# A graph-attention kernel's setup: first tiles prepared by VectorE, operand rows filled without DRAM, one scaling table made in the first pair

**Profiler page.** How to read it: one execution, slowest core, us unless ns; L and a number is a source line. 1 busy time by engine, 2 the same in 40 slices (tenths; PEclk the granted TensorE clock), 3 DMA queues, 4 the chain that set the end, 5 groups by cost and what they waited for, 6 DMA issues and landing times.

```text
span 1686.7 us, 37942 instructions
## 1 busy us (share of the span) xinstructions
PE 1421.6 (84%) x13278; PEld 606.3 (36%) x13278; DVE 1548.7 (92%) x1570; ACT 1490.4 (88%) x1542; POOL 915.0 (54%) x673
## 2 busy tenths in 40 slices
PE   5888888888888888888888888888888885799997
PEld 3222222222222222222222222222222234799997
DVE  4999999999999999999999999999999988777865
ACT  2999999999999999999999999999999985768874
POOL 3666666666666667666666676666666743000000
PEclk8799999999999999999999999999999998899998
DMA  5011111111111211111112111111121101988774
GB/s 169 28 52 51 53 52 52 53 52 53 57 50 52 76 50 50 51 52 51 50 51 75 50 50 51 51 51 50 51 75 50 50 27 28 364 273 316 274 274 145
DMA packets 50135, 147.83 MB, mean 88 GB/s; under 512 B 6600, under 2 KB 15304, under 8 KB 50024
## 3 DMA queue, kind: packets, MB, share of 16 engines
q1 hardware_dynamic: 50008, 146.84, 26.2%
q10 hardware_dynamic: 64, 0.13, 0.1%
HBM read 144.26 MB, written 2.69 MB: 87 GB/s over the span
## 4 chain that ended last, share of the span: by engine, by line
DVE 38%; PE 37%; issue 21%; DVEq 2%; ACT 0%; POOL 0%; DMA 0%; SPq 0%; POOLq 0%; ACTq 0%
DVE big L970 35%; PE ps L650 14%; PE ps L528 11%; PE ps L535 5%; PE ps L549 5%; DVEq L968 2%; PE ps L595 1%; DVE fifth L1172 1%; DVEq L970 0%; PE ps L500 0%; POOL big L484 0%; DVE stat L1181 0%; PE ps L508 0%; DMA big<-xT 0%; DVE y_sum L1162 0%
## 5 line engine op out<-in xcount | busy, mean ns | idle before, releaser
L970 DVE SCALAR_TENSOR_TENSOR big<-ps,low_d,fifth 128x1024 f32<-128x1024 f32 x1024 | 1232.4, 1276 | 33.0 <-PE ps L535 31.0
L706 ACT ACTIVATE big<-big,w_exp 128x1024 f32<-128x1024 f32 x1024 | 1152.0, 1144 | 80.3 <-DVE big L970 55.2
L549 PE MATMUL ps<-big,h_tile 128*32 128x256 f32 x8192 | 629.3, 391 | 0.0
L535 PE MATMUL ps<-q_rows,pick_sb 24*128 24x512 bf16 x2048 | 400.1, 387 | 169.0 <-DVE big L970 169.0
L423 POOL TENSOR_TENSOR fifth<-fifth,adj_in 128x1024 f32<-128x1024 f32 x130 | 331.2, 2568 | 377.5 <-DVE fifth L884 377.5
L535 PEld LDWEIGHTS ps<-q_rows,pick_sb 24*128 24x128 bf16 x2048 | 96.3, 91 | 644.4 <-DVE big L970 560.6
L549 PEld LDWEIGHTS ps<-big,h_tile 128*32 128x32 f32 x8192 | 175.5, 108 | 226.7 <-issue 190.6
L430 POOL TENSOR_TENSOR rest<-rest 128x1024 bf16<-128x1024 f32 x130 | 246.7, 1898 | 10.2
L428 POOL TENSOR_TENSOR rest<-adj_in 128x1024 f32<-128x1024 f32 x130 | 246.2, 1894 | 0.0
L650 PE MATMUL ps<-fifth,big 128*128 (+1 forms) x2048 | 231.4, 277 | 2.8 <-DVE big L1221 2.8
L650 PEld LDWEIGHTS ps<-fifth,big 128*128 128x128 f32 x2048 | 231.2, 194 | 2.9 <-DVE big L1221 2.9
(11 more groups left out here) (131 smaller groups left out, 291.7 us busy)
## 6 DMA issues: line engine op xcount, KB each, us to landing
adj_in<-adjT SPq DMA_DIRECT2D x128, 512.0 KB, 3.9
agg<-adjT SPq DMA_DIRECT2D x128, 512.0 KB, 5.3
z_wide<-z_inv_rows SPq DMA_DIRECT2D x32, 128.0 KB, 4.8
big<-xT SPq DMA_DIRECT2D x4, 512.0 KB, 5.6
adj_in<-x SPq DMA_DIRECT2D x4, 512.0 KB, 4.2
out<-big SPq DMA_DIRECT2D x8, 256.0 KB, 5.9
big<-pick SPq DMA_DIRECT2D x1, 512.0 KB, 7.0
q_rows<-part_dram SPq DMA_DIRECT2D x2, 192.0 KB
```

Source lines behind the costliest of these rows:

```text
L535: last = nc.tensor.matmul(z_ps[:, q, b, :], pick_sb[b * HP:b * HP + QT, h, :], q_rows[b * HP:b * HP + QT, ib * IB + b * HALF:ib * IB + (b ...
L549: last = nc.tensor.matmul(acc[c * HP:(c + 1) * HP, g, b, half * QUART:(half + 1) * QUART], h_tile[:, q, g * HG + c, :], weights[:, q, g * ...
L706: nc.scalar.activation(weights[:, q, h, :], weights[:, q, h, :], ACT.Exp, scale=w_exp[:, h:h + 1]).then_inc(weight_ready, 1)
L970: nc.vector.scalar_tensor_tensor(out=weights[:, q, h, :], in0=z_ps[:, q, :, :].rearrange("p b n -> p (b n)"), scalar=low_d[:, bass.ds((jt ...
```

**Starting point.**

| what | value |
|---|---|
| time, median of 3 runs | 1689.91 us (1687.1 to 1691.11) |
| the profiled execution's own time | 1688.52 us |
| its span | 1686.7 us |
| VectorE busy | 1548.7 us (92%) |
| ScalarE busy | 1490.4 us (88%) |
| TensorE busy | 1421.6 us (84%) |
| GpSimd busy | 915.0 us (54%) |
| chain that ended last, by engine | VectorE 38%, TensorE 37%, issue 21% |

**Task.**

```python
def layer0(x, adj, W, attn_src, attn_dst, edge_W, edge_b, fuse_W, fuse_b, ln_g, ln_b):
    h = (x @ W.T).reshape(n, H, D)
    a_src = einsum('nhd,hd->nh', h, attn_src)
    a_dst = einsum('nhd,hd->nh', h, attn_dst)
    attn = a_src[:, None, :] + a_dst[None, :, :]
    attn = attn + adj[:, :, None] * edge_W[:, 0] + edge_b
    attn = where((adj > 0)[:, :, None], attn, -inf)
    attn = where(attn >= 0, attn, 0.2 * attn)
    attn = softmax(attn, axis=1)
    h_out = einsum('ijh,jhd->ihd', attn, h).reshape(n, H * D)
    ...                              # fuse_W, layer norm, relu
x = layernorm(x + layer0(x, adj, ...))
x = layernorm(x + layer1(x, adj, H_v))   # softmax over adj * scores, then a weighted sum
```

**Patch.** VectorE takes over from GpSimd the parts of the first two adjacency tiles; the first tile's `no_edges` and first subtraction stand ahead of q's split, the rest behind it. The adjacency's first DMAs are issued earlier. q's parts go from `q_parts` straight into `q_rows`, 24 DMAs in all, of which the first block's six are waited for before the first pair and the rest at slot 5. ScalarE copies d out of PSUM beside `hid` and loads its exponential table at the start. The largest d, `f_all`'s subtraction, product and exponential, and the centred fuse weights move into slots 1 to 3 of the first pair, which with its successor is taken out of VectorE's loop. `q_dram` now holds both halves of `q_all`, and the range of q is reduced after the last pair of the first layer, from a copy read back from DRAM. GpSimd's first work is now behind its wait for `f_ready`. Declarations are left out below.

```diff
@@ -306,21 +307,34 @@
             sp.dma_start(proj[:, 0:F], wT).then_inc(consts_in, 16)
             for c in range(NX):
                 sp.dma_start(xT_all[:, c * (N // NX):(c + 1) * (N // NX)], xT[:, c * (N // NX):(c + 1) * (N // NX)]).then_inc(xT_in[c], 16)
+            for r in range(2):
+                sp.dma_start(adj_in[:, r, :], adjT[r * P:(r + 1) * P, :]).then_inc(adj_arrived[r], 16)
             sp.dma_start(ident_sb[:, :], ident).then_inc(later_in, 16)
             sp.dma_start(pick_in, pick).then_inc(later_in, 16)
-            for r in range(2):
-                sp.dma_start(adj_in[:, r, :], adjT[r * P:(r + 1) * P, :]).then_inc(adj_arrived[r], 16)
             sp.dma_start(fuse_sb[:, :, :], fuse).then_inc(later_in, 16)
             sp.dma_start(rows_sb[:, :, :], rows.partition_broadcast(P)).then_inc(later_in, 16)
-            sp.wait_ge(q_split, 3)
-            for c in range(4):
-                sp.dma_start(part_dram.rearrange("(s r) n -> r s n", s=3)[:, :, c * QC * HALF:(c + 1) * QC * HALF],
-                             q_parts[c * HP:c * HP + H]).then_inc(q_parts_out, 16)
-            sp.wait_ge(q_parts_out, 4 * 16)
-            for c in (0, HP):
-                sp.dma_start(q_rows[c:c + QT, :], part_dram).then_inc(q_rows_in, 16)
             for r in range(2, AHEAD):
                 sp.dma_start(adj_in[:, r, :], adjT[r * P:(r + 1) * P, :]).then_inc(adj_arrived[r], 16)
+            def part_rows(c, n):
+
+                for b in range(NH):
+                    sp.dma_start(q_rows[b * HP + n * H:b * HP + n * H + H, c * QC * HALF:(c + 1) * QC * HALF],
+                                 q_parts[c * HP:c * HP + H, n, :]).then_inc(q_rows_later_in if c else q_rows_in, 16)
+
+            sp.wait_ge(q_split, 1)
+            for c in range(4):
+                part_rows(c, 0)
+            sp.wait_ge(q_split, 2)
+            part_rows(0, 1)
+            sp.wait_ge(q_split, 3)
+            part_rows(0, 2)
+            for c in range(4):
+                sp.dma_start(q_dram[:, c * QC * HALF:(c + 1) * QC * HALF], q_all[c * HP:c * HP + 2 * H, :]).then_inc(q_out, 16)
+            for c in range(1, 4):
+                for n in range(1, 3):
+                    part_rows(c, n)
+            sp.wait_ge(q_out, 4 * 16)
+            sp.dma_start(q_check[:, :], q_dram.rearrange("h (a b) -> (h a) b", b=CH)).then_inc(q_check_in, 16)
             def adj_tiles(kk):
 
                 for r in range(AHEAD):
...
@@ -436,10 +450,6 @@
                                         f_all[:, bass.ds(jt * H, H)].unsqueeze(2).to_broadcast([P, H, D]), ALU.mult)
                 nc.gpsimd.tensor_copy(h_tile[:, q, :, D:DV], f_all[:, bass.ds(jt * H, H)].unsqueeze(2)).then_inc(h_tile_ready, 1)
 
-            no_edge_minus(0, 0)
-            no_edge_minus(1, 1)
-            adj_parts(0, 0, 0)
-            adj_parts(1, 1, 1)
             pool.wait_ge(f_ready, 1)
             pool.wait_ge(hid_ready, NT // HT)
 
...
@@ -509,15 +519,16 @@
                                             start=t % 2 == 0, stop=True, skip_group_check=True)
                 last.then_inc(hid_mm, 1)
             pe.wait_ge(later_in, LATER * 16)
-            pe.wait_ge(d_max_ready, 1)
-            nc.tensor.matmul(ps[0:H, 7, 0:P], d_max[:, :], ident_sb[:, :], start=True, stop=True).then_inc(d_rows_mm, 1)
-            pe.wait_ge(zeroed, 5)
-            pe.wait_ge(d_diag_ready, 1)
-            nc.tensor.matmul(ps[:, 0, 0:H], ones[:, :], top_diag[:, :], start=True, stop=True).then_inc(d_top_mm, 1)
             pe.wait_ge(hid_ready, NT // HT)
-            pe.wait_ge(q_rows_in, 2 * 16)
-            pe.wait_ge(setup_ready, 1)
+            pe.wait_ge(d_ready, NT // HT)
+            pe.wait_ge(q_rows_in, 3 * NH * 16)
             pe.wait_ge(id_ready, 2)
+
+            def largest_d():
+
+                pe.wait_ge(zeroed, 5)
+                pe.wait_ge(d_diag_ready, 1)
+                nc.tensor.matmul(ps[:, 0, 0:H], ones[:, :], top_diag[:, :], start=True, stop=True).then_inc(d_top_mm, 1)
 
             def raw_edges(kp, m, q, r):
 
...
@@ -560,6 +571,11 @@
                     if h == 0:
                         raw_edges(kp, m, q, r + q)
                     next_head(ib, q, h)
+                    if s == 1 and start and not previous:
+                        pe.wait_ge(d_max_ready, 1)
+                        nc.tensor.matmul(ps[0:H, 1, 0:P], d_max[:, :], ident_sb[:, :], start=True, stop=True).then_inc(d_rows_mm, 1)
+                    if s == 3 and start and not previous:
+                        largest_d()
                     if s == 1 and second:
                         pe.wait_ge(agg_ready[1], ib * NH)
                     if previous or not start:
...
@@ -582,6 +598,7 @@
                 pair(ib, kp + PAIRS - 1, m + PAIRS // 2 - 1, 2, stop=True)
 
             block_sums(0, False)
+            pe.wait_ge(q_rows_later_in, 9 * NH * 16)
             for ib in range(1, NB):
                 block_sums(ib, True)
             def projected(m, c):
...
@@ -666,6 +683,8 @@
 
         @block.scalar
         def _(act):
+            act.wait_ge(zeroed, 4)
+            nc.scalar.activation(table_col[:, :], hx_tile[:, D:DV], ACT.Exp)
             act.wait_ge(heads_ready, 1)
             for k in range(QC):
                 act.wait_ge(q_mm, 1)
...
@@ -676,22 +695,18 @@
                 act.wait_ge(neg_ready, AHEAD + k + 1)
                 nc.scalar.activation(vals[:, r, IB:2 * IB], vals[:, r, 0:IB], ACT.Abs, scale=1.0 / ALPHA).then_inc(abs_ready, 1)
 
-            act.wait_ge(q_summed, QC)
-            for c in range(4):
-                act.dma_start(q_dram[:, c * QC * HALF:(c + 1) * QC * HALF], q_all[c * HP + H:c * HP + 2 * H, :]).then_inc(q_out, 16)
             for i in range(NT // HT):
                 act.wait_ge(hid_mm, i + 1)
                 nc.scalar.copy(hid[:, i * HT * F:(i + 1) * HT * F].rearrange("p (b t f) -> p b t f", t=2, f=F),
                                ps[:, i % 3 * 2:i % 3 * 2 + 2, :].rearrange("p b (t f) -> p b t f", t=2)[:, :, :, 0:F]).then_inc(hid_ready, 1)
+                nc.scalar.copy(d_all[:, i * HT * H:(i + 1) * HT * H].rearrange("p (b t h) -> p b t h", t=2, h=H),
+                               ps[:, i % 3 * 2:i % 3 * 2 + 2, :].rearrange("p b (t f) -> p b t f", t=2)[:, :, :, F:F + H]).then_inc(d_ready, 1)
                 if i == 2:
                     act.wait_ge(later_in, LATER * 16)
                     nc.scalar.activation(id_4[:, :], ident_sb[:, :], ACT.Identity, scale=4.0).then_inc(id_ready, 1)
                     nc.scalar.copy(pick_sb[:, :, :], pick_in[0:QB]).then_inc(id_ready, 1)
-                if i in (3, 5):
-                    both_signs((i - 3) // 2, (i - 3) // 2)
-            act.wait_ge(f_exp_ready, 1)
-            nc.scalar.activation(f_all[:, :], f_all[:, :], ACT.Exp).then_inc(f_ready, 1)
-            act.wait_ge(q_out, 4 * 16)
+            for r in range(2):
+                both_signs(r, r)
 
             def leave(ib, g):
 
...
@@ -699,11 +714,14 @@
                 for b in range(NH):
                     nc.scalar.copy(agg[:, g, bass.ds(ib * IB + b * HALF, HALF)], acc[:, g, b, :]).then_inc(agg_ready[g], 1)
 
-            def pair(ib, kp, r, previous=False):
+            def pair(ib, kp, r, previous=False, first=False):
                 for s in range(SLOTS):
                     h, q = s // 2, s % 2
                     act.wait_ge(score_ready, SC0 + kp * SLOTS + s + 1)
                     nc.scalar.activation(weights[:, q, h, :], weights[:, q, h, :], ACT.Exp, scale=w_exp[:, h:h + 1]).then_inc(weight_ready, 1)
+                    if s == 2 and first:
+                        act.wait_ge(f_exp_ready, 1)
+                        nc.scalar.activation(f_all[:, :], f_all[:, :], ACT.Exp).then_inc(f_ready, 1)
                     if s == 2 and previous:
                         leave(ib - 1, 0)
                     if s == 9 and previous:
...
@@ -909,6 +927,8 @@
             link(nc.vector.tensor_tensor(col_b[:, :], col_w[:, 0:1], col_w[:, 1:2], ALU.subtract))
             nc.vector.tensor_scalar(col_b[:, :], col_b[:, :], 4.0, None, ALU.mult).then_inc(heads_ready, 1)
             sign = [dve.snap(nc.vector.value_load(w_sign[0:1, h:h + 1], min_val=0, max_val=1) * IB) for h in range(H)]
+            no_edges(0, 0)
+            nc.vector.tensor_tensor(rest[:, 0, :], adj_in[:, 0, :], upper(adj_in[:, 0, :]), ALU.subtract).then_inc(rest_ready, 1)
             dve.wait_ge(q_summed, QC)
             link(nc.vector.tensor_copy(q_parts[:, 0, :], q_all))
             dve.sem_inc(q_split, 1)
...
@@ -917,14 +937,23 @@
             dve.sem_inc(q_split, 1)
             link(nc.vector.tensor_tensor(q_rest, q_rest, q_parts[:, 1, :], ALU.subtract))
             nc.vector.tensor_copy(q_parts[:, 2, :], q_rest).then_inc(q_split, 1)
-            no_edges(0, 0)
+
+            def first_minus(r):
+
+                dve.wait_ge(no_edge_ready, r + 1)
```

(86 more changed lines are left out.)

**Predicted.** The prediction took GpSimd's chain behind f's exponential to hold the first gather until about 47.1 us instead of 49.80; with 2.7 us saved and everything later as before, it expected 1687.2 us, between 1683.5 and 1690.5.

**Effect.** The kernel needs nearly the same time, 0.33% less.

The changed kernel took 1683.82 us (median of 7, 1682.4 to 1685.94) against 1689.91 us (the median of 7 as well). The ratio over all runs is 0.9967, 95% interval 0.9957 to 0.9977: faster by 0.33%, clear of the noise. The profiled execution took 1682.4 us, its span is 1680.6 us.

What follows compares the result with a forecast made beforehand.

Steps and rivals of the forecast that it cites:

- the setup's ten microseconds are mostly lost to GpSimd: Setup: first score ten us earlier, but GpSimd, behind f's exponential at 37.3 us, delivers `h_tile` at 47.1; gather 2.7 us earlier.
- the terms given for it: Setup, to the first score: split starts at about 14.7 us, takes 5 us, then VectorE owes about 9.5 us.
- the reductions of q's range are free: Behind the first layer's last score: reductions of about 1.2 us fall into VectorE's wait of 7.25 us and cost nothing.
- from then on everything runs as before: From the first gather on: everything runs as in the kernel before, 2.7 us sooner.
- The slower case: Setup: q's 24 small DMAs land late, TensorE's first slots and f slip 8 us, gather at 55 us, time 1695.
- The faster case: Setup: GpSimd's chain proves no gate, ten microseconds would stay, time 1680 us.

**Why the prediction was right in the total, partly by luck.**

**The measured gain has three parts.** The medians lie 6.1 us apart, 1683.8 against 1689.9. Between the two profiled executions, which are 6.1 us apart, 3.7 us came from the setup, 5.9 us from shorter pairs throughout the first layer, and 5.15 us were given back in one wait ahead of the second layer; the remaining 1.7 us are small differences in the middle and the second layer, of a size that other pairs of executions show too. The prediction was 1687.2 us, between 1683.5 and 1690.5, and only the first part was in it. That the range holds the measured time, by 0.3 us, is partly luck: a gain of 5.9 us and a loss of 5.15 us that it did not foresee nearly cancel. With the loss taken away, by leaving out code that never runs, the changed kernel took 1679.4 us, outside the range.

**Right: the setup's ten microseconds are mostly lost to GpSimd.** It was forecast that the first score would come ten microseconds earlier, near 29.5 us (the terms given for it add up to 29.2), but that GpSimd, which now starts only when f's exponential is there, would hold the first gather until 47.1, so that 2.7 us stay. Measured were 28.9 us for the score (39.6 before) and 46.1 for the gather (49.8 before), with TensorE idle for 3.6 us until GpSimd's `h_tile` arrived: 3.7 us stay. The extra microsecond came from f, whose exponential started at 36.2 us where 37.3 was forecast; another execution of the same setup, with the gather at 47.2, lies on the forecast. With f made ahead of the first pair and the pairs back in their loop, the first gather started at 44.0 us although the first score came 4.1 us later. So moving f into the first pair brought the scores forward and held up the engine that the gather waits for.

**Right: the reductions of q's range are free.** They moved behind the last score, took 1.2 us, and VectorE's wait there shrank from 7.25 to 6.07 us, so that its next instruction starts 8.46 us behind the last score in both kernels.

**Wrong: "from then on everything runs as before".** The step took for granted that pairs taken out of a loop leave the loop's other rounds as they were. Taking VectorE's first two pairs out of its loop changed every later pair: the register work in front of a score fell from 93 to 57 ns and two further additions of 40 ns in each pair went away. In the trace a round of two pairs has 33 plain register operations on VectorE's sequencer instead of 37. At the seam between pairs, where VectorE has just waited for TensorE, that work is on the path: two steps from score to score there became 39 and 54 ns shorter. Together 0.09 us over the 63 pairs behind the first make 5.9 us. The taken-out pairs alone, put into the old kernel, made the same register work and gained 5.7 us from the third pair on.

**Wrong in the same step: what lies behind the pairs moved along VectorE's instruction stream.** In the built program the change puts it 60 instructions further along, the taken-out pairs alone 68. Ahead of the score maximum VectorE jumps over a repeat of the middle stage, which these inputs never need; the code that it skips is the same in both kernels. There it stood idle for 6.45 us instead of 1.30, and the difference lies wholly behind the branch: 5.68 us to the next instruction instead of 0.53. The taken-out pairs alone showed the same wait, 6.50 us, and so took nothing measurable off the old kernel's time (ratio 0.9996, 0.9986 to 1.0006). With 121 instructions removed from inside the branch, where they never run, the wait was 1.30 us again and the kernel took 1679.4 us, 9.8 us less than the old one in the same session. So the place of the code causes the wait; that it is a fetch of instructions is argued.

The Trainium skill, "Runtime: NRT & Kernel Launch", section "Instruction fetch mechanics", says that prefetch is sequential and that a taken branch whose target is not in the instruction memory forces a DMA fetch of the target's page. The traces fit that: in the changed kernel one instruction packet of about 8 KB moves in the long wait, in the old kernel with the pairs taken out two, and none in the short waits. The page gives no price; here the wait grew by 5.15 us, with the DMA engines 97% busy on the second layer's loads.

**The alternatives that were named.** The slower case, that q's small transfers land late and the first slots slip by 8 us, did not occur: TensorE began the first raw edges at 25.8 us, some 3.7 us after the first tile's parts were done (22.2 us; what it waited for the profile does not name, and q's first rows, whose last transfer was issued by 23.8 us, fit), but its first slot was done at 28.6 us, and the first score came only when VectorE had finished its own instructions, at 28.8. The faster case, all ten microseconds kept because GpSimd is no gate, did not occur either. Letting GpSimd start its tile work before f is there did free the gather of it, but the gather came at 47.2 us all the same: VectorE's small instructions on the way to f then ended only behind GpSimd's, 3.5 us later in all, and TensorE's clock accounts for the rest.

**What to carry to other kernels.**

Follow a shortened setup to the first instruction that needs every engine's product, and ask which engine's chain got later when another's got shorter: here an exponential moved behind two scores kept GpSimd waiting and ate two thirds of the gain. A pair taken out of a loop is not neutral: compare the sequencer's register work in front of the costly instruction, and look for a new idle time at the next branch, before the difference is credited to the work that was moved. Where a wait names no releaser and stands behind a branch, shorten or lengthen code that never runs and see whether it moves.

**What the runs showed of the hardware.**

VectorE instructions with two SBUF inputs waited for a running GpSimd instruction to end. Where GpSimd worked beside them, 0.42 us became 1.60 and 2.00, and an 8x8 product went from 0.15 to 0.92 us. The kernel before shows it too: there the 8x8 product took 1.30 us and ended at 32.48, with GpSimd's instruction that ends at 32.46, and f's product of two SBUF tiles took 1.03 us. The subtraction ahead of that product, with one of its inputs in PSUM, took its 0.42 us beside a running GpSimd instruction, and the scores, which read one input from PSUM, took the same 1275 ns with and without. The Trainium skill, "GPSIMD Engine Reference", section "1. Specifications", names this contention for VectorE instructions with two SBUF inputs; these traces agree, and give its size: the instruction ends 0.02 us (8x8) or 0.28 us (128x256) after GpSimd's.
